# Loading an expert's first weights per item, and making them the stationary side of the first layer

## What was changed

The first layer's weights of all eight experts no longer stay in SBUF. Each item loads its expert's (0.5 MB) from HBM into a ring of four, on the queue of SyncE that loads the item's rows, and the load waits for the first layer of the item four before. In the first layer the weights are now the stationary side: eight products of 128 by 128 by 128 where there were two of 128 by 128 by 512. The output then has the hidden features on its partitions, as the second layer wants it, so the copy to SBUF and the four turns by the identity are gone, and the GELU reads the product's PSUM bank, of which there are two. The GELU of an item stands in the step of its first layer, one step earlier than before. The buffers for normalising the rows at the start, which share the weights' space, go from eight to six.

```diff
+W1B = 4
...
-LBUF = 8
+LBUF = 6
...
-        w1, w2 = sb("w1", [P, NX, KD, H]), sb("w2", [P, NX, KH, D])
+        w1, w2 = sb("w1", [P, W1B, KD, H]), sb("w2", [P, NX, KH, D])
...
+
+        def loaded_row(eng, row):
+
+            return nc.values_load_multi_w_load_instructions(row, engines=(eng.engine,), skip_runtime_bounds_check_because="bounded where used")[1]
 
...
+                if i == 0:
+                    for q in range(LBUF):
+                        sp.wait_ge(pre_out[q], 16 * (len(range(q, NLB, LBUF)) + (q == (NLB - 1) % LBUF)))
+                b, e = loaded_row(sp, item_be[:, i])
+                b = nc.s_assert_within(b, 0, NX * BLOCKS - 1, skip_runtime_bounds_check_because="a block of the queues")
+                e = nc.s_assert_within(e, 0, NX - 1, skip_runtime_bounds_check_because="the block's expert")
                 if i >= XI:
                     sp.wait_ge(y_ready, i - XI + 1)
-                at = sp.value_load(item_b[:, i:i + 1], min_val=0, max_val=NX * BLOCKS - 1)
-                sp.dma_start(xi[i % XI][:], blocks[bass.ds(at, 1)].rearrange("o p f -> p (o f)")).then_inc(xi_in[i % XI], 16)
+                sp.dma_start(xi[i % XI][:], blocks[bass.ds(b, 1)].rearrange("o p f -> p (o f)")).then_inc(xi_in[i % XI], 16)
+                if i >= W1B:
+                    sp.wait_ge(h_summed, i - W1B + 1)
+                sp.dma_start(w1[:, i % W1B], w1_in[:, bass.ds(e, 1)].rearrange("p o k h -> p (o k) h")).then_inc(w1_in_sem[i % W1B], 16)
...
             def up(i):
+                pe.wait_ge(w1_in_sem[i % W1B], 16 * (i // W1B + 1))
+                pe.wait_ge(xiT_ready, i + 1)
+                if i >= 2:
+                    pe.wait_ge(hT_ready, i - 1)
+                for j in range(KH):
+                    for b in range(KD):
+                        done = nc.tensor.matmul(B_H[i % 2][:, j * P:(j + 1) * P], w1[:, i % W1B, b, j * P:(j + 1) * P], xiT[i % 2][:, b, :],
+                                                start=b == 0, stop=b == KD - 1)
+                done.then_inc(h_summed, 1)
+
+            def down(i):
                 if i == 0:
-                    pe.wait_ge(w_in, 16 * 2 * NX)
+                    pe.wait_ge(w_in, 16 * NX)
                 pe.wait_ge(listed, part_of_item(i) + 1)
-                e = pe.value_load(item_e[:, i:i + 1], min_val=0, max_val=NX - 1)
-                pe.wait_ge(xiT_ready, i + 1)
-                if i:
-                    pe.wait_ge(h_ready, i)
-                for b in range(KD):
-                    done = nc.tensor.matmul(B_H[:], xiT[i % 2][:, b, :], w1[:, bass.ds(e, 1), b, :].rearrange("p o h -> p (o h)"),
-                                            start=b == 0, stop=b == KD - 1)
-                done.then_inc(h_summed, 1)
-
-            def turn_h(i):
-                pe.wait_ge(h_ready, i + 1)
-                if i:
-                    pe.wait_ge(hT_ready, i)
-                for j in range(KH):
-                    done = nc.tensor.transpose(B_HT[:, j * P:(j + 1) * P], h_sb[i % 2][:, j * P:(j + 1) * P], ident[:])
-                done.then_inc(h_turned, 1)
-
-            def down(i):
                 e = pe.value_load(item_e[:, i:i + 1], min_val=0, max_val=NX - 1)
                 pe.wait_ge(hT_ready, i + 1)
                 if i:
@@ -686,12 +696,6 @@
                                             start=j == 0, stop=j == KH - 1)
                 done.then_inc(y_summed, 1)
...
             def turns(plan, fast):
                 for t in plan:
-                    for a, b, _, _ in t.steps[:1]:
-                        step_up(a, b)
+                    for _, b, _, _ in t.steps[:1]:
+                        if b >= 0:
+                            up(b)
...
                     for a, b, c, _ in t.steps[1:]:
-                        step_up(a, b)
+                        if b >= 0:
+                            up(b)
                         step_down(a, c)
...
                 for e in range(NX):
-                    act.dma_start(w1[:, e], w1_in[:, e]).then_inc(w_in, 16)
                     act.dma_start(w2[:, e], w2_in[:, e]).then_inc(w_in, 16)
...
-            def copy_h(i):
-                act.wait_ge(h_summed, i + 1)
-                if i >= 2:
-                    act.wait_ge(h_turned, i - 1)
-                nc.scalar.activation(h_sb[i % 2][:], B_H[:], ACT.Copy).then_inc(h_ready, 1)
-
             def gelu(i):
                 if i == 0:
                     act.wait_ge(b1_in_sem, 16)
                 act.wait_ge(listed, part_of_item(i) + 1)
                 e = act.value_load(item_e[:, i:i + 1], min_val=0, max_val=NX - 1)
-                act.wait_ge(h_turned, i + 1)
+                act.wait_ge(h_summed, i + 1)
                 if i >= 2:
                     act.wait_ge(y_summed, i - 1)
                 for j in range(KH):
-                    done = nc.scalar.activation(hT[i % 2][:, j, :], B_HT[:, j * P:(j + 1) * P], ACT.Gelu,
+                    done = nc.scalar.activation(hT[i % 2][:, j, :], B_H[i % 2][:, j * P:(j + 1) * P], ACT.Gelu,
                                                 bias=b1T[:, bass.ds(e * KH + j, 1)])
                 done.then_inc(hT_ready, 1)
-
-            def step_up(a, b):
-                if a >= 0:
-                    gelu(a)
-                if b >= 0:
-                    copy_h(b)
...
-                    for a, b, _, _ in t.steps[:1]:
-                        step_up(a, b)
+                    for _, b, _, _ in t.steps[:1]:
+                        if b >= 0:
+                            gelu(b)
...
-                    for a, b, c, _ in t.steps[1:]:
-                        step_up(a, b)
+                    for _, b, c, _ in t.steps[1:]:
+                        if b >= 0:
+                            gelu(b)
                         if c >= 0:
                             copy_xiT(c)
```

More of the change, by code:

```diff
@@ L237, in build @@
         sems = lambda name, n: [sem(f"{name}{i}") for i in range(n)]
-        B_SUM, B_TURN, B_XI, B_H, B_HT, B_Y, B_NODE, B_GATE = [
+        B_SUM, B_TURN, B_XI, B_H0, B_H1, B_Y, B_NODE, B_GATE = [
             s.enter_context(nc.psum_tensor(f"bank{i}", [P, 512], F32)) for i in range(8)]
+        B_H = B_H0, B_H1
         acc = sb("acc", [P, KD, RCOLS + W])
-        w1, w2 = sb("w1", [P, NX, KD, H]), sb("w2", [P, NX, KH, D])
+        w1, w2 = sb("w1", [P, W1B, KD, H]), sb("w2", [P, NX, KH, D])
         b1T, b2B = sb("b1T", [P, NX * KH]), sb("b2B", [P, NX, D])
@@ L258, in build @@
         in_win, sums_n = sb("in_win", [P, CG]), sb("sums_n", [W, D])
-        pre_rows = [a[:, 2 * i:2 * i + 2].rearrange("p e k n -> p (e k n)").rearrange("p (j f) -> p j f", f=D) for a in (w1, w2) for i in range(NX // 2)]
+        pre_rows = [a[:, 2 * i:2 * i + 2].rearrange("p e k n -> p (e k n)").rearrange("p (j f) -> p j f", f=D) for a in (w1, w2) for i in range(a.shape[1] // 2)]
+        assert len(pre_rows) == LBUF
         pre_bn, pre_mv = ring("pre_bn", 2, [P, LB, 6]), ring("pre_mv", 2, [P, LB, 2])
@@ L284, in build @@
         item_new, item_t, item_e_f = sb("item_new", [1, NI]), sb("item_t", [1, NI]), sb("item_e_f", [1, NI])
-        item_b, item_e = sb("item_b", [1, NI], I32), sb("item_e", [1, NI], I32)
+        item_be = sb("item_be", [1, NI, 2], I32)
+        item_b, item_e = item_be[:, :, 0], item_be[:, :, 1]
         blank = sb("blank", [P, XW])
@@ L290, in build @@
         empty = xi[0]
-        xiT, h_sb, hT, y_sb = ring("xiT", 2, [P, KD, P]), ring("h_sb", 2, [P, H]), ring("hT", 2, [P, KH, P]), ring("y_sb", 2, [P, D])
-        base_b = hT[0][:].rearrange("p k n -> p (k n)")[:, 0:NG].bitcast(I32)
-        wins_i, wins_f, iota_g = h_sb[0][0:1, 0:NG].bitcast(I32), h_sb[0][0:1, NG:2 * NG], h_sb[1][0:1, 0:NG]
+        xiT, hT, y_sb = ring("xiT", 2, [P, KD, P]), ring("hT", 2, [P, KH, P]), ring("y_sb", 2, [P, D])
+        hT_flat = [a[:].rearrange("p k n -> p (k n)") for a in hT]
+        base_b, iota_g = hT_flat[0][:, 0:NG].bitcast(I32), hT_flat[0][0:1, NG:2 * NG]
+        wins_i, wins_f = hT_flat[1][0:1, 0:NG].bitcast(I32), hT_flat[1][0:1, NG:2 * NG]
         win_sums = xiT[0][:, :, 0:WG]
@@ L312, in build @@
         sent, blank_out, tails_in = sems("sent", NK), sem("blank_out"), sem("tails_in")
-        xi_in, xi_turned, xiT_ready, h_summed, h_ready, h_turned, hT_ready, y_summed, y_biased, y_ready, y_out, result_i_ready = (
-            sems("xi_in", XI), sem("xi_turned"), sem("xiT_ready"), sem("h_summed"), sem("h_ready"), sem("h_turned"), sem("hT_ready"),
+        xi_in, w1_in_sem, xi_turned, xiT_ready, h_summed, hT_ready, y_summed, y_biased, y_ready, y_out, result_i_ready = (
+            sems("xi_in", XI), sems("w1_in", W1B), sem("xi_turned"), sem("xiT_ready"), sem("h_summed"), sem("hT_ready"),
             sem("y_summed"), sem("y_biased"), sem("y_ready"), sems("y_out", 2), sem("result_i_ready"))
@@ L687, in down @@
                 done.then_inc(y_summed, 1)
-            def step_up(a, b):
-                if a >= 0:
-                    turn_h(a)
-                if b >= 0:
-                    up(b)
```

## What the kernel has to compute

```python
def _L0_gnn_ref(features, edge_src, edge_dst, edge_weight, W, b):
    msgs = features[edge_src] * edge_weight[:, None]            # 212,500 edges, rows of 256
    agg = jax.ops.segment_sum(msgs, edge_dst, num_segments=N_NODES, indices_are_sorted=True)
    return jnp.einsum('ni,oi->no', agg, W) + b

def _L0_ffn_ref(x, gate_w, gate_b, W1, b1, W2, b2):             # 8 experts, W1 256x512, W2 512x256
    ...
    probs = jax.nn.softmax(xf @ gate_w + gate_b, axis=-1)
    top2_vals, top2_idx = jax.lax.top_k(probs, 2)
    cw = jnp.zeros((N, Ee), dtype=xf.dtype).at[jnp.arange(N)[:, None], top2_idx].add(top2_vals)

    def step(acc, params):
        w1, bb1, w2, bb2, we = params
        h = jax.nn.gelu(xf @ w1 + bb1, approximate=False)
        y = h @ w2 + bb2
        return (acc + we[:, None] * y, None)
    out, _ = jax.lax.scan(step, jnp.zeros_like(xf), (W1, b1, W2, b2, cw.T))
    ...
x = x + _L0_gnn_ref(_layernorm(x, axis=-1), src, dst, edge_weight, L0_gnn_W, L0_gnn_b)
x = x + _L0_ffn_ref(_layernorm(x, axis=-1)[None], ...)[0]
```

## Baseline

| | before |
|---|---|
| median of three runs | 2954.43 us |
| the profiled execution's own time; its span | 2958.51 us; 2956.7 us |
| TensorE's mean granted clock | 0.869 |
| GpSimd busy, of 600 to 2400 us | 451.92 + 455.86 + 451.61 us |
| TensorE busy, of 600 to 2400 us | 459.48 + 455.49 + 487.36 us |
| GpSimd busy, of the last 157 us | 28.27 us |
| TensorE busy, of the last 157 us | 123.63 us |
| GpSimd's waits for TensorE (L603), 150 to 260 us | 23.6 us, longest 16.7 us |
| weight load of the first layer as it stands (L667), mean of one | 194 ns |
| TensorE's waits for the GELU before four second layers, 2688 to 2760 us | 2.91, 2.84, 6.17, 8.22 us |
| moved in all; DMA share in 600 to 2400 us | 432.24 MB; 0.43, 0.51, 0.49 |

### Its profile

The page is one execution under the profiler, slowest core; times in us unless marked ns, Lnnn a source line. Parts: engine busy times, 40 slices in busy tenths (PEclk is TensorE's granted clock), DMA queues, the critical chain, the costliest instruction groups (busy, mean ns, idle before and its releaser), DMA issues.

```text
span 2956.7 us, 40846 instructions
## 1 busy us (share of the span) xinstructions
PE 2196.5 (74%) x9206; PEld 1482.4 (50%) x9207; DVE 1409.3 (48%) x5982; ACT 740.5 (25%) x1985; POOL 2013.2 (68%) x2107
## 2 busy tenths in 40 slices
PE   3656755984876977966966877978877887776695
PEld 2433533653654655644644654655555555544463
DVE  8855434453453443453454453443555555454422
ACT  3410200330221332321321221322322222222242
POOL 6657777777777777777777777777777777751121
PEclk8777977897988988988988987989998899887798
DMA  9663433443444443445555444434455564542423
GB/s 337 225 237 115 127 116 115 136 126 121 129 139 123 133 126 122 139 147 163 173 165 163 145 131 132 132 118 125 138 168 161 161 194 148 158 131 85 151 86 109
DMA packets 231445, 432.24 MB, mean 146 GB/s; under 512 B 47020, under 2 KB 158542, under 8 KB 228006
## 3 DMA queue, kind: packets, MB, share of 16 engines
q0 software_dynamic: 100368, 275.72, 31.3%
q1 hardware_dynamic: 128246, 144.38, 15.4%
q10 hardware_dynamic: 2592, 9.45, 0.8%
HBM read 326.80 MB, written 102.56 MB: 145 GB/s over the span
## 4 chain that ended last, share of the span: by engine, by line
POOL 50%; issue 20%; PE 15%; DVE 11%; DMA 3%; ACT 1%; ACTq 1%; DVEq 0%; SPq 0%; POOLq 0%
POOL rows L363 40%; POOL slots L391 5%; PE bank L599 5%; POOL results L396 5%; PE bank L685 4%; PE bank L667 3%; DVE spread L976 1%; DMA results<-y_sb,result_i 1%; PE bank L676 1%; DMA got<-results 1%; DVE y_sb L1154 1%; DVE item_t L1124 1%; DVE square_n L1023 1%; DVE pre_bn L932 1%; DVE bn L955 0%
## 5 line engine op out<-in xcount | busy, mean ns | idle before, releaser
L363 POOL DMA_INDIRECT rows<-xhat,src_t x1536 | 1470.0, 957 | 476.4 <-issue 464.4
L599 PE MATMUL bank<-rows,spread 128*80 128x256 f32 x3328 | 910.2, 435 | 324.8 <-issue 160.1
L599 PEld LDWEIGHTS bank<-rows,spread 128*80 128x80 f32 x3328 | 564.1, 175 | 607.6 <-issue 320.4
L685 PE MATMUL bank<-w,hT 128*128 x1848 | 489.1, 411 | 115.3 <-ACT hT L822 66.9
L685 PEld LDWEIGHTS bank<-w,hT 128*128 128x128 f32 x1848 | 366.2, 205 | 229.1 <-issue 180.9
L667 PE MATMUL bank<-w,xiT 128*128 x924 | 452.0, 612 | 11.6 <-ACT xiT L805 2.2
L989 DVE TENSOR_TENSOR acc<-acc,bank 128x160 f32 x208 | 67.0, 322 | 755.4 <-PE bank L589 730.3
L396 POOL DMA_INDIRECT results<-y_sb,result_i x231 | 226.8, 982 | 237.4 <-DVE y_sb L1157 181.3
L976 DVE TENSOR_SCALAR spread<-iota_w,dst_rel,wgt 128x80 f32<-128x80 f32 x1536 | 378.5, 340 | 0.2
L1153 DVE CAST result_i<-xi 128x1 int32 x231 | 35.1, 152 | 620.6 <-PE bank L685 339.1
L822 ACT ACTIVATE hT<-bank,b1T 128x128 f32<-128x128 f32 x924 | 263.4, 367 | 217.8 <-PE bank L676 212.2
(11 more groups left out here) (159 smaller groups left out, 1755.3 us busy)
## 6 DMA issues: line engine op xcount, KB each, us to landing
xi<-slots SPq DMA_DIRECT2D x231, 136.0 KB, 2.7
got<-results SPq DMA_DIRECT2D x97, 256.0 KB
rows<-xhat,src_t POOLq DMA_INDIRECT x1536
x_t<-in_x SPq DMA_DIRECT2D x97, 128.0 KB
x_d<-x_t SPq DMA_DIRECT2D x97, 128.0 KB, 2.3
res<-x_d SPq DMA_DIRECT2D x97, 128.0 KB
out_nodes<-res SPq DMA_DIRECT2D x97, 128.0 KB
w<-in_x SPq DMA_DIRECT2D x12, 1024.0 KB, 12.7
```

The lines of the kernel that those rows point to most:

```text
L363: pool.indirect_dma_start(rows[q][:, c, :], None, x if g < RAW else xhat, bass.IndirectOffsetOnAxis(ap=src_t[:, g * CG + c:g * CG + c + 1] ...
L599: done = nc.tensor.matmul(B_SUM[0:W, 0:D], spread[g % 2][:, c, :], rows[q][:, c, :], start=c == 0, stop=c == CG - 1)
L685: done = nc.tensor.matmul(B_Y[:, 0:D], hT[i % 2][:, j, :], w2[:, bass.ds(e, 1), j, :].rearrange("p o f -> p (o f)"), start=j == 0, stop=j ...
```

## Forecast, written ahead of the run

The prediction took GpSimd as the limit from about 200 us until the last gather, so only the start and end could move. Start -8, first layer +8, GELU waits -10 sum to -10 us: 2944 us, range 2918 to 2978.

## Measured

The edit hardly moved the run time (-0.2%).

| | before | after |
|---|---|---|
| median, 13 runs of each | 2955.19 us | 2949.92 us (2944.02 to 2954.33) |
| ratio | | 0.998, 95% interval 0.9971 to 0.9988 |
| the profiled execution's own time; span | 2958.51; 2956.7 us | 2947.81; 2946.0 us |
| moved in all | 432.24 MB | 549.31 MB |
| ScalarE busy | 740.5 us | 610.5 us |

The kernel is faster by about 5 us, 0.2%.

The account below looks back on a forecast made before the run.

Parts of the forecast that it names:

- Half of the weights leave ScalarE's burst at the start: At the start, half of the large transfers leave ScalarE's one burst of both layers' weights: about 8 us saved.
- The ring of six row buffers costs nothing: At the start, six row buffers should cost nothing, as a store has over a turn to land.
- In the gather phase GpSimd sets the pace: From about 200 us until the last gather GpSimd is the limit; TensorE or ScalarE work taken or added stays off the path.
- Removing the turning of h gains nothing: In the items after the gathers, the turning, 0.60 us for four, hides beside the turned input's copy: no gain.
- sixteen records of 128 columns cost 0.2 us an item more: First layer after the gathers: sixteen records taken at 2.2 us against 1.98, +0.2 us for some 40 items, +8 us.
- the prediction's lower estimate of 2.0: First layer: sixteen records' weights alone take 2.0 us, by the 0.51 us for four 8-column records.
- The strongest way to slower: First layer: 128-column products wait for weight loads, 194 ns each, adding 1.2 us to 40 tail items: about 2990 us; slower 0.24.
- The second layer no longer waits for a GELU of its own step: After the gathers, GELU waits of 20 us over four turns go; half counted, 10 us, since those turns await routing.
- 121 MB more, but four steps of lead cover it: Loads per item: 0.5 MB each adds 121 MB, covered by four steps of lead, so no time was counted.

## Afterwards

### Why the prediction was right, and where its sum was not

The main cause: the kernel is faster by only 0.2% because gains that come to about 25 us, two of them of about 10 us each at the start and in the last routing, are mostly eaten by the weights that each item now loads. With every load cut from 0.5 MB to 16 KB, and all instructions and waits kept, the kernel took 2928.59 us, 0.9916 of the time before; with the full loads it takes 2949.92 us, 0.998. The difference of the two ratios, 0.64% of 2955 us, is 19 us: that is what moving the weights costs.

The prediction forecast 2944 us, faster, in a range of 2918 to 2978 us, and gave 0.54 to faster and 0.22 to a change within 0.2%. The range held. The time fell, and the interval of the ratio, 0.9971 to 0.9988, lies below 1, but the change is so small that it stands on the border of those two cases. The sum was -8 us at the start, +8 us in the first layer, -10 us in the last stretch, and nothing for the loads. Point by point:

- *Half of the weights leave ScalarE's burst at the start: 8 us.* Right. ScalarE's pause while it issues fell from 17.21 to 6.97 us, GpSimd's wait from 16.71 to 6.60 us, and the gathers from group 16 on started 9.6 us earlier. With the old kernel's eight first-layer loads moved to SyncE's queue, the same bytes at the same moment, the pause was 6.32 us and the kernel took 2944.52 us, 0.9962 of before: what holds ScalarE up is its own issuing, not the bytes that are moved. The Trainium skill, page "DMA: Bandwidth & Descriptors", section "Issuing engines are not separate DMA queues", says that issuing from several engines only saves the time on the sequencer, "which is usually small relative to the DMA itself". Here that time was on the path, and it was 10 us.
- *The ring of six row buffers costs nothing.* No run had it apart, but with the loads per item and the six buffers alone, and the first layer as it had been, the start was as early as with the whole change, 10.1 us.
- *In the gather phase GpSimd sets the pace, so work taken from TensorE and ScalarE there gains nothing.* Nearly. With loads of 16 KB the gathers gained another 4.4 us between group 16 and the last one; with the old first layer, and only the first weights moved to SyncE's queue, they gained 0.6 us there.
- *Removing the turning of h gains nothing, and sixteen records of 128 columns cost 0.2 us an item more, 8 us in all.* For a steady item the first half is right: it took 4.49 us from one first layer to the next, 4.48 before. Outside of steady items the absent copy and turning did gain: with the GELU kept at its later step the changed kernel took 2954.58 us, 4 us less than with the loads per item alone (2958.54 us). The second half is mis-sized. The sixteen took 2.02 us, as the prediction's lower estimate of 2.0 had it, and the four had taken 1.98 us: +8 us was about 0.
- *The strongest way to slower: each record waits for its weight load, 3.2 us an item.* It did not come about. Sixteen times 194 ns is 3.1 us, and the sixteen records took 2.02 us; the sixteen weight loads took 1.86 us in the same stretch, from 2802.21 us on where the matmuls ran from 2802.24 us on. So the loads run beside the matmuls, and their records overlap each other. The Trainium skill, page "TensorE: Matmul & The Clock Gate", section "Step-by-step: what each phase is for", says that the next weights are loaded ahead while a matmul runs; the trace agrees, 1.86 us of loads beside 2.02 us of matmuls.
- *The second layer no longer waits for a GELU of its own step: half of 20 us.* Right. Those waits, 20.1 us before, are gone, 12.8 us of them come back as waits for the choice of the experts, and the stretch of the last routing is 9.9 us shorter in the profiles. With the GELU put back to the later step they return, 15.6 us, and the kernel took 2954.58 us, 4.7 us above the changed kernel. With the loads per item alone, and the first layer and the GELU as they had been, it took 2958.54 us, 8.6 us above. So the new first layer with the GELU in its step is worth some 9 us, and the GELU's earlier step is about half of it.
- *121 MB more, but four steps of lead cover it.* This is the step that failed. The lead does nearly cover the weights themselves: TensorE waited 6.6 us for them between 200 and 2550 us, where GpSimd is the limit, and 1.15 us at one item behind the last routing. What it does not cover are the other transfers. In a routing turn three loads went out within 3.1 us, the DMA engines were 1.00 busy at 339 GB/s in the next 4 us (0.39 and 130 GB/s in the old kernel), and a result's scatter took 6.8 us to its next use instead of 2.6. VectorE's choice of the experts, the ranking and the sums stand behind that scatter, and GpSimd's gather waited 4.60 instead of 0.77 us. A second turn, near 1950 us, went from 1.42 to 4.81 us. By the last gather only 2.8 of the 9.6 us were left. With loads of 16 KB the scatter took 2.6 us again and the gathers were 16.2 us ahead. The Trainium skill, page "DMA: Bandwidth & Descriptors", section "Issuing engines are not separate DMA queues", says that transfers of all issuing engines run on the same 16 DMA engines and interleave; the trace agrees, since GpSimd's scatter is slowed by SyncE's loads.

So the forecast of -10 us came near the measured -5 us by luck, because errors stood against each other. The +8 us of the first layer did not come. With the small loads, at 0.9916, the kernel is about 25 us faster than before (0.84% of 2955 us), 7 us more than the two gains of 8 and 10 us: the profile then shows 11.8 us at the start, 4.4 us in the gather phase and 13.4 us in the stretch of the last routing. And the loads, put at nothing, cost 19 us.

Left open: a third long wait for the sums, near 2460 us (3.66 us before, 5.01 after), stays at 4.8 us with the small loads, so the loads alone do not explain it. How much of the 19 us is owed to the bytes and how much to the number of packets is open too.

### What to carry to other kernels

A transfer that is covered by its own lead is not free: look at what shares the DMA engines in the moments when several go out together, and whether a short transfer that somebody waits for in order is among them. The mean DMA share between 600 and 2400 us, 0.58 after and 0.47 before, says little about that; a window of 4 us around the wait does. And a burst of loads costs the engine that issues it: here the same eight loads were worth about 11 us on another queue (0.9962 of 2955 us), twice what the whole change brought.

### What had not been expected of the hardware

Issuing eighteen transfers, sixteen of 0.5 MB, held ScalarE up 17.21 us, and ten of them, eight of 0.5 MB, 6.97 us. The later ones of a burst are the dear ones: four of the last five took 1.4 to 2.9 us each, those a few microseconds earlier 0.3 to 0.6 us. With the same sixteen loads sent by two engines, eight each, at the same time, the eight took 4.4 us on ScalarE and 4.2 us on SyncE. Why one engine's burst grows dear is not shown. And a weight load of 128 by 128 shows 195 ns in the records, though sixteen of them, each with a matmul of 128 columns behind it, pass in 2.02 us, 126 ns each: the length of a weight load's record is no measure of what it costs.
